# Bias tables and second-expert weight transposes moved into the first experts' stage, with the weights kept in DRAM between

**Profiler page.** The page is one execution under the profiler, slowest core; times in us unless marked ns, Lnnn a source line. Parts: engine busy times, 40 slices in busy tenths (PEclk is TensorE's granted clock), DMA queues, the critical chain, the costliest instruction groups (busy, mean ns, idle before and its releaser), DMA issues. The chain is left out here.

```text
span 2799.6 us, 34092 instructions
## 1 busy us (share of the span) xinstructions
PE 2355.8 (84%) x11509; PEld 1128.8 (40%) x11509; DVE 1768.8 (63%) x3372; ACT 1282.0 (46%) x1998; POOL 534.7 (19%) x719
## 2 busy tenths in 40 slices
PE   5999989999656578988888797889888797884998
PEld 3433344333445333444433434424443534343433
DVE  5676766767522557756657373667657474665898
ACT  3654546545222336654636254436647355361221
POOL 0000000000044333322223041523324031230000
PEclk9999999999778789999998898989999898997999
DMA  3000000000222232212130221232121221302343
GB/s 97 1 1 1 1 1 0 1 1 1 70 80 55 75 91 79 61 38 66 41 94 19 57 61 27 73 85 67 37 72 50 57 72 31 87 1 63 87 94 76
DMA packets 134670, 137.70 MB, mean 49 GB/s; under 512 B 28592, under 2 KB 106064, under 8 KB 132304
## 3 DMA queue, kind: packets, MB, share of 16 engines
q1 hardware_dynamic: 132464, 131.48, 17.6%
q0 software_dynamic: 2048, 4.20, 0.5%
HBM read 47.30 MB, written 17.04 MB: 23 GB/s over the span
## 5 line engine op out<-in xcount | busy, mean ns | idle before, releaser
L1497 ACT ACTIVATE work<-work 128x1024 f32<-128x1024 f32 (+24 forms) x304 | 281.2, 932 | 510.1 <-DVE work L1582 508.9
L1582 DVE TENSOR_TENSOR work<-ps,hid_tab 128x512 f32<-128x512 f32 (+30 forms) x768 | 352.6, 510 | 203.2 <-PE ps L1428 200.9
L1542 POOL TENSOR_TENSOR arena<-arena,score_tab 128x512 f32<-128x512 f32 (+27 forms) x384 | 360.9, 942 | 586.1 <-PE ps L1428 586.1
L1428 PE MATMUL ps<-arena,kron 64*128 64x512 f32 (+24 forms) x1216 | 319.6, 606 | 116.4 <-DMA arena<-xT 74.7
L564 ACT ACTIVATE ca_p<-ca_s,exp_shift 128x1024 f32<-128x1024 f32 x256 | 271.4, 1110 | 251.5 <-PE ca_s L507 251.5
L1438 PE MATMUL ps<-work,kron 128*64 128x512 f32 (+24 forms) x1216 | 306.4, 582 | 41.9 <-DVE mx L1592 30.7
L1414 PE MATMUL ps<-kT,qs 128*128 128x512 f32 (+7 forms) x768 | 302.3, 521 | 9.2 <-DVE stage L1562 5.4
L576 DVE TENSOR_TENSOR ca_acc<-ca_acc,ca_p 128x1024 f32<-128x1024 f32 x192 | 233.1, 1214 | 72.3 <-ACT ca_p L564 65.5
L507 PE MATMUL ca_s<-qT,kT 64*128 64x512 f32 x1024 | 259.4, 626 | 3.6 <-PEq L66 3.6
L518 PE MATMUL ca_o<-ca_p,V 128*64 128x512 f32 x1024 | 247.5, 605 | 0.0
L1453 PE MATMUL ps<-ident,arena 128*128 128x128 f32 x1152 | 205.7, 305 | 35.1 <-ACT arena L1509 20.9
(11 more groups left out here) (255 smaller groups left out, 3002.3 us busy)
## 6 DMA issues: line engine op xcount, KB each, us to landing
arena<-stage SPq DMA_DIRECT2D x80, 256.0 KB, 3.5
arena<-xT SPq DMA_DIRECT2D x80, 256.0 KB, 3.5
wb<-expert_weights SPq DMA_DIRECT2D x32, 512.0 KB, 6.3
queries<-arena SPq DMA_DIRECT2D x16, 512.0 KB, 3.5
stage<-queries SPq DMA_DIRECT2D x14, 512.0 KB, 4.3
arena<-stage SPq DMA_DIRECT2D x16, 224.0 KB, 3.1
arena<-xT SPq DMA_DIRECT2D x16, 224.0 KB, 3.2
arena<-stage SPq DMA_DIRECT2D x16, 192.0 KB, 2.9
```

The source lines that it names most:

```text
L1428: last = nc.tensor.matmul(hp(m, a)[:, 0:groups * w].rearrange("p (g w) -> p g w", g=groups), kron1[half, :], F(n)[half, :, :], start=True, ...
L1497: nc.scalar.activation(h2, h2, ACT.Gelu).then_inc(gelu_made, 1)
L1542: last = nc.gpsimd.tensor_tensor(f, f, score_tab[:, start:start + w], op=ALU.add)
L1582: last = nc.vector.tensor_tensor(hs(n)[:, a * BANK + i * w:a * BANK + i * w + w], hp(m, a)[:, i * w:i * w + w], hid_tab[:, start:start + w ...
```

**Starting point.**

| what | value |
|---|---|
| median of 3 runs | 2797.3 us (2793.45 to 2797.37) |
| profiled execution | 2801.53 us, span 2799.6 us |
| TensorE busy | 2355.8 us (84%) |
| VectorE busy | 1768.8 us (63%) |
| ScalarE busy | 1282.0 us (46%) |
| GpSimd busy | 534.7 us (19%) |
| hardware DMA queue | 131.48 MB, 17.6% of 16 engines |

**Task.**

```python
x = x + ga * L0_attn(layernorm(x)...)
x = x + gb * L0_ffn(layernorm(x)..., Wr, W1, b1, W2, b2)
x = x + ga * L1_attn(layernorm(x)...)        # inside:
    dist = abs(pos[None, :] - pos[:, None])
    kerple = -softplus(log_p) * log1p(softplus(log_a) * dist)
    hdn = gelu(concat([scores, kerple]) @ w1 + b1)
    scores = scores + kerple + (hdn @ w2 + b2)
x = x + gb * L1_ffn(layernorm(x)...)         # inside:
    logits = x @ router_weight.T
    gu = einsum('ech,eoh->eco', xe, gate_up_proj)     # 32 experts
    ye = einsum('eci,ehi->ech', silu(g) * u, down_proj)
    shared = silu(x @ shared_gate.T) * (x @ shared_up.T) @ shared_down.T
```

**Change tried.** The 46 small loads move from the end of the first experts' stage to a block near the start of the program, behind two loads of zeros that SyncE issues there. The six loads of the second experts' raw weights move from layer 1's second layer norm to layer 0's second layer norm, between the router's loads and the first experts' weights. The blocks `kerple_tables` and `prepare_second` go: their instructions stand in the first experts' stage, where TensorE transposes the raw weights after the routing counts and ScalarE, in place of VectorE, copies them out. SyncE then stores the transposed weights to DRAM (128 rows of 6,944 float32), and loads them in layer 1's second layer norm; the router waits for them. The small block that clears three tiles before the first experts goes too, its work joining the block near the start. Five of the result tiles and the gathered rows now lie in the space of the raw weights.

```diff
+class SecondRaw:
+    def load(self, sp, ins, raw_in):
+        sp.dma_start(self.gu[:, :, :], ins["L1_ffn_gate_up_proj"].rearrange("e o h -> o e h")).then_inc(raw_in, 16)
+        sp.dma_start(self.dn[:, :, :], ins["L1_ffn_down_proj"].rearrange("e h i -> h e i")).then_inc(raw_in, 16)
+        sp.dma_start(self.rw[:, :], ins["L1_ffn_router_weight"]).then_inc(raw_in, 16)
...
 def first_experts(...)
         @block.sync
...
+                if k == 0:
+                    sp.wait_ge(banked_out, sum(copies))
+                    sp.dma_start(second_dram, second.all[:, :]).then_inc(second_stored, 16)
...
-            loads(sp)
         @block.tensor
...
+            pe.wait_ge(raw_in, 96)
+            for n, (src, _) in enumerate(batches):
+                if n >= 2:
+                    pe.wait_ge(banked_out, sum(copies[:n - 1]))
+                for j, x in enumerate(src):
+                    size = x.shape[0]
+                    last = nc.tensor.transpose(Z[n % 2][:, j * P:j * P + size], x, ident[0:size, 0:size])
+                last.then_inc(banked, 1)
+            pe.wait_ge(tab_made, 1)
+            for to, lo, hi in table:
+                last = nc.tensor.matmul(to[:, 0:hi - lo], w1k[0:64, :], hid_tab[0:64, lo:hi], start=True, stop=True)
+            last.then_inc(multiplied, 1)
         @block.scalar
...
+            for n, (_, to) in enumerate(batches):
+                act.wait_ge(banked, n + 1)
+                for at, view in to:
+                    nc.scalar.activation(at, view(Z[n % 2]), ACT.Copy).then_inc(banked_out, 1)
...
-def prepare_second(core, ident, raw, raw_in, guT, dnT, rwT, sgT, suT, sdT):
...
 def route_second(...)
         @block.tensor
         def _(pe):
+            pe.wait_ge(second_in, 16)
...
-def kerple_tables(core, loaded, par, b1, b2, w1k, kron1, kron2, hid_tab, score_tab):
...
 def program(...)
...
                         for k in range(TOP0):
                             sp.dma_start(slot_x[k][0:HALF0, :].rearrange("(c p) d -> p c d", p=P),
                                          zero[:, :].unsqueeze(1).to_broadcast([P, HALF0 // P, D])).then_inc(slots_zeroed, 16)
+                        sp.wait_ge(zeroed, 3)
+                        load_kerple(core, sp, *kerple)
 
                     @block.vector
                     def _(dve):
                         dve.wait_ge(weights_in, 48)
+                        for t in (kron1, kron2, w1k):
+                            nc.vector.memset(t[:, :], 0.0).then_inc(zeroed, 1)
...
+                def load_experts(sp):
+                    m0.load_router(sp, ins, router_in)
+                    raw.load(sp, ins, raw_in)
+                    m0.load(sp, ins, experts_in)
...
+                def load_second(sp):
+                    sp.wait_ge(second_stored, 16)
+                    sp.dma_start(second.all[:, :], second_dram).then_inc(second_in, 16)
```

More of the change, by code:

```diff
@@ L619, with __init__, part @@
 HALF0 = E0 * CAP0
+NPAIR = E1 // 2
+class SecondWeights:
+    COLS = 4 * NPAIR * I1 + NPAIR * D + E1 + 2 * SI + 2 * D
+    def __init__(self, core, c):
+        self.all = core.sbuf(c, "second", [P, self.COLS])
+        at = 0
+        def part(cols):
+            nonlocal at
+            at += cols
+            return self.all[:, at - cols:at]
+        self.guT = part(4 * NPAIR * I1).rearrange("p (m s e i) -> p m s e i", s=2, e=2, i=I1)
+        self.dnT = part(NPAIR * D).rearrange("p (m h) -> p m h", h=D)
+        self.rwT, self.sgT, self.suT = part(E1), part(SI), part(SI)
+        self.sdT = part(2 * D).rearrange("p (a h) -> p a h", h=D)
@@ new lines, with __init__, batches @@
+class SecondRaw:
+    def __init__(self, core, c):
+        self.gu, self.dn = core.sbuf(c, "gu", [P, E1, D]), core.sbuf(c, "dn", [P, E1, I1])
+        self.rw, self.sd = core.sbuf(c, "rw", [E1, D]), core.sbuf(c, "sd", [P, SI])
+        self.sg, self.su = core.sbuf(c, "sg", [P, 2, D]), core.sbuf(c, "su", [P, 2, D])
+    def load(self, sp, ins, raw_in):
+        sp.dma_start(self.gu[:, :, :], ins["L1_ffn_gate_up_proj"].rearrange("e o h -> o e h")).then_inc(raw_in, 16)
+        sp.dma_start(self.dn[:, :, :], ins["L1_ffn_down_proj"].rearrange("e h i -> h e i")).then_inc(raw_in, 16)
+        sp.dma_start(self.rw[:, :], ins["L1_ffn_router_weight"]).then_inc(raw_in, 16)
+        sp.dma_start(self.sg[:, :, :], ins["L1_ffn_shared_gate"].rearrange("(a p) h -> p a h", p=P)).then_inc(raw_in, 16)
+        sp.dma_start(self.su[:, :, :], ins["L1_ffn_shared_up"].rearrange("(a p) h -> p a h", p=P)).then_inc(raw_in, 16)
+        sp.dma_start(self.sd[:, :], ins["L1_ffn_shared_down"]).then_inc(raw_in, 16)
+    def batches(self, to):
+        out = []
+        for k in range(NPAIR // 2):
+            out.append(([self.gu[:, 4 * k + e, :] for e in range(4)],
+                        [(to.guT[:, 2 * k + a, :, :, :], lambda z, a=a: z[:, 256 * a:256 * a + 256].rearrange(
+                            "h (e s i) -> h s e i", e=2, s=2)) for a in range(2)]))
+        for k in range(NPAIR // 4):
+            out.append(([self.dn[:, 8 * k + 2 * e:8 * k + 2 * e + 2, :].rearrange("p a i -> p (a i)") for e in range(4)],
+                        [(to.dnT[:, 4 * k:4 * k + 4, :], lambda z: z[:, :].rearrange("p (a h) -> p a h", a=4))]))
+        out.append(([self.sg[:, 0, :], self.sg[:, 1, :], self.su[:, 0, :], self.su[:, 1, :]],
+                    [(to.sgT, lambda z: z[:, 0:SI]), (to.suT, lambda z: z[:, SI:2 * SI])]))
+        out.append(([self.sd[:, 0:P], self.sd[:, P:SI], self.rw[:, :]],
+                    [(to.sdT, lambda z: z[:, 0:SI].rearrange("p (a h) -> p a h", a=2)),
+                     (to.rwT, lambda z: z[:, SI:SI + E1])]))
+        return out
@@ L630, in __init__, with load_router @@
         self.W2, self.b2 = sb("m0_w2", [P, E0 * F0 // P, D]), sb("m0_b2", [P, E0 * D])
-    def load(self, sp, ins, router_in, experts_in):
-        nc = sp
+    def load_router(self, sp, ins, router_in):
         sp.dma_start(self.Wr[:, :], ins["L0_ffn_Wr"]).then_inc(router_in, 16)
@@ L637, in load @@
         sp.dma_start(self.trash[:, :], ins["const_trash"]).then_inc(router_in, 16)
+    def load(self, sp, ins, experts_in):
         sp.dma_start(self.W1[:, :, :], ins["L0_ffn_W1"].rearrange("e p f -> p e f")).then_inc(experts_in, 16)
@@ L640, in load, with first_experts @@
         sp.dma_start(self.b2[:, :], ins["L0_ffn_b2"].rearrange("(a e) d -> a (e d)", a=1).to_broadcast([P, E0 * D])).then_inc(experts_in, 16)
-def first_experts(core, X, xT, ident, tri, ones, gate_fm, m0, slot_x, slot_y, router_in, experts_in, slots_zeroed, loads):
+def first_experts(core, X, xT, ident, tri, ones, gate_fm, m0, slot_x, slot_y, router_in, experts_in, slots_zeroed, kerple, raw, second, second_dram, raw_in, second_stored):
     nc, ins = core.nc, core.ins
-    (logits_made, act_step, dve_step, pick_made, counts_made, spread_made, back_made, rows_made, gate_rows_made, b1_in,
+    kerple_in, par, b1k, b2k, w1k, kron1, kron2, hid_tab, score_tab = kerple
+    (banked, banked_out, kerple_act, kerple_dve, tab_made, multiplied, logits_made, act_step, dve_step, pick_made, counts_made, spread_made, back_made, rows_made, gate_rows_made, b1_in,
      index_made, scattered0, scattered1, xs_in0, xs_in1, xs_in2, xs_in3, turned, turned_out, h_made, g_made,
      y_made, y_copied, y_stored0, y_stored1, y0_in, y1_in0, y1_in1, y1_in2, y1_in3, mixed) = core.signals(
-        "logits_made act_step dve_step pick_made counts_made spread_made back_made rows_made gate_rows_made b1_in "
+        "banked banked_out kerple_act kerple_dve tab_made multiplied logits_made act_step dve_step pick_made counts_made spread_made back_made rows_made gate_rows_made b1_in "
         "index_made scattered0 scattered1 xs_in0 xs_in1 xs_in2 xs_in3 turned turned_out h_made g_made "
@@ L675, in first_experts @@
         G = [core.sbuf(c, "g", [P, CAP0]) for _ in range(GRING)]
-        ys = [core.sbuf(c, "ys", [P, 3, D]) for _ in range(NU)]
-        yg = [core.sbuf(c, "yg", [P, TT, D]) for _ in range(TOP0)]
+        spare = raw.dn[:, :, :].rearrange("p e i -> p (e i)")
+        ys = [spare[:, 3 * D * i:3 * D * i + 3 * D].rearrange("p (c d) -> p c d", d=D) for i in range(5)]
+        ys = [core.sbuf(c, "ys", [P, 3, D]) for _ in range(NU - 5)] + ys
+        yg = [raw.gu[:, k * TT:(k + 1) * TT, :] for k in range(TOP0)]
         psl = core.psum(c, "logits", TT * E0)
@@ L680, in first_experts @@
         Z = [core.psum(c, "z", BANK) for _ in range(2)]
-        Hp = [core.psum(c, "hp", CAP0) for _ in range(2)]
-        Yp = [core.psum(c, "yp", 3 * D) for _ in range(2)]
+        ab = core.sbuf(c, "ab", [P, 2])
+        ex = core.sbuf(c, "ex", [P, 2])
+        Hp = [core.psum(c, "hp", BANK) for _ in range(2)]
+        Yp = [core.psum(c, "yp", BANK) for _ in range(2)]
+        table = [(Hp[0], 0, BANK), (Hp[1], BANK, 2 * BANK), (Yp[0], 2 * BANK, TABLE)]
+        batches = raw.batches(second)
+        copies = [len(to) for _, to in batches]
         block = c.enter_context(nc.Block())
@@ L747, in _ @@
```

(193 more changed lines are left out.)

**Estimate beforehand.** Short serial stretches between blocks, each ending with its slowest stream, SyncE's issuing included, were taken as the bound. Removed blocks -26, small loads +22.5, raw weights +14.5 gave +11 us: 2808 us, range 2799 to 2817.

**After the run.** Run time stayed within half a per cent, up by 0.42%.

The changed kernel took 2810.27 us (median of 8 runs, 2801.06 to 2813.22) against 2797.34 us before (8 runs, 2792.65 to 2802.3). The ratio is 1.0042, with a 95% interval of 1.0027 to 1.0057: slower by 11.7 us (0.0042 x 2797.3), between 7.6 and 15.9.

The account below looks back on a forecast made before the run.

Parts of the forecast that it names:

- The block that makes the bias tables goes: Between layer 1's first layer norm and projection: removing the table block saves about 11.8 us, a 0.7 us barrier left.
- The block that transposes the second experts' weights goes: Between layer 1's second layer norm and router: about 13.5 us go, if the stored weights are there by 2545 us.
- The small block that cleared three tiles goes: Before layer 0's first experts: one small block less gives about 1 us.
- The moved instructions cost nothing: First experts' stage: moved instructions should fit into the wait for scattered rows and cost nothing.
- The small loads hold the barrier near the start: Block near the start: 46 small loads at 0.43 us and a gap each add 21 to 24 us.
- The raw weights, queued ahead, delay the last issue of layer 0's second layer norm: Layer 0's second layer norm: raw weights' 13.7 us of issuing starts the routing later, plus 14 to 15 us.
- The sum, plus 11 us: Whole kernel: -26 + 22.5 + 14.5, or +11 us, so 2808 us; slower by over 0.2% had chance 0.80.
- The way to the other side: Both barriers: raw weights don't prolong last issue, small loads fill waits; 10 us added, 16 gained; faster by over 0.2%: 0.09.

Follow-up runs that it names:

- the three experiments: Changed kernel with 46 small loads issued in layer 0's first attention block (2783.47 us), last load issued after the layer norm's barrier (2797.0 us), or both edits (2773.18 us).

**Why the prediction was right.**

The main cause of the slowdown is that the change made SyncE issue loads in two blocks whose barriers then waited for its last issue (a block ends only when every engine has left it, SyncE with its issues too): 25.4 us for the 46 small loads near the start and 13.0 us for the second experts' raw weights in layer 0's second layer norm, against about 26 us that it saved elsewhere. Moving only SyncE's issues past those two barriers, with all computation and all bytes kept, brought 2810.27 us down to 2773.18 us, 0.9912 of the kernel before (0.9879 to 0.9945). The prediction was 2808 us, slower, from a sum of minus 26 (two blocks and a small one removed), plus 22.5 (small loads) and plus 14.5 (raw weights).

- **The block that makes the bias tables goes, minus 11.8 us: right.** Layer 1's first layer norm with that block took 26.42 us, and 15.00 us without: 11.42 us.
- **The block that transposes the second experts' weights goes, minus 13.5 us, if the stored weights arrive in time: right.** From the start of layer 1's second layer norm to the router's first matmul it took 28.12 us, and 14.66 us after: 13.46 us. The one load of the stored weights took 10.7 us to land, within the layer norm.
- **The small block that cleared three tiles goes, minus 1 us: right.** From the end of layer 0's attention to the start of the next layer norm it took 2.04 us before (736.85 to 738.89), and 0.69 us after (760.73 to 761.42).
- **The moved instructions cost nothing, since they fit into the wait for the scattered rows: right.** They ended at 824.21 us, and the rows that TensorE was to transpose next came at 836.06. From the router's first matmul to VectorE's last bias add the stage took 131.36 us before, 130.53 us after, and 130.1 to 130.7 us in the three experiments. That is the sum of two small effects, neither of which the prediction named: the first rows came 44.73 us after the router's first matmul, against 44.01 us before, and from there to the last bias add it took 85.80 us in the changed kernel and in all three experiments, against 87.35 us. In the first of these parts TensorE was busy for 24.33 us, against 13.70 us; in the second its granted clock was 0.98 of 2.4 GHz, against 0.95. What made either effect was not tested.
- **The small loads hold the barrier near the start, plus 21 to 24 us: right in kind, a little small.** The start of the first projection went from 41.07 to 66.49 us, 25.42 us. The term counted 46 issues at 0.46 us, 21.2 us. It left out 3.2 us at the start: the first two issues took 4.10 us, right behind the two transfers of zeros, where two such issues took 0.9 us further on, and 0.81 us in the run that issued them in the attention. (That the transfers of zeros held them is likely, but no run moved those alone.) It left out 1.0 us at the end: the projection started 1.76 us after SyncE's last issue, against 0.79 us before. With the small loads issued in the first attention instead, the projection started at 41.70 us and the kernel took 2783.47 us, 0.9942 of the kernel before.
- **The raw weights, queued ahead, delay the last issue of layer 0's second layer norm, plus 14 to 15 us: right in kind, a little large.** The stretch went from 16.89 to 29.91 us, 13.02 us. The raw weights took 13.64 us to issue (763.36 to 777.00), and the last load then hung 11.67 us, as it had before (11.78 us). The prediction called the queue ahead of it full; the runs show that an issue hangs right behind large loads (that of the hidden biases took 10.04 us there, and 0.38 us after the hang), not how full a queue is. With the last load alone issued past the barrier the stretch took 19.36 us and the kernel 2797.0 us, 0.9998 of the kernel before.
- **The sum, plus 11 us: right.** The terms as measured give -11.42 - 13.46 - 1.35 + 25.42 + 13.02 = +12.2 us; the ratio gives +11.7 us (7.6 to 15.9). That the sum came so close is in part luck: of its two errors in size, 2.9 us too little for the small loads and 1.5 us too much for the raw weights, one took back half of the other.
- **The way to the other side, 2781 us, did not occur.** It was that the queue would take the raw weights without holding the last issue any longer, and that the small loads would issue in waits that exist already. The layer norm's engines were done at 775.30 us and its barrier opened after 790.10; near the start VectorE stood 28.12 us at the barrier.

What the sum left out is about as large as what one profile can settle. The spans of the two profiled executions differ by only 3.4 us, since the stretches that the sum does not count were shorter after: layer 1's attention by 4.49 us, the first experts' stage by 2.80 us, layer 0's attention by 1.5 us. Layer 1's attention, whose code did not change, took 1585.45 us before, 1580.96 us after, and 1584.07, 1578.62 and 1581.25 us in the experiments, so its part is spread between executions. The time after the last expert unit is a steadier gain: from VectorE's last bias add to the last row of X it took 29.90 us before and 26.86 us after (26.4 to 27.0 us in the experiments). Before, SyncE issued the small loads beside that gather. No run put them back there alone, so that this is the reason is only argued. With these 3.0 us the sum would be +9.2 us, still within the interval.

The Trainium skill's page "DMA: Bandwidth & Descriptors", section "Issuing engines are not separate DMA queues", says that the sequencer's time to start a DMA is usually small relative to the DMA itself. For a single load the trace agrees: one of 2 KB took 0.42 us to issue, of 1.6 us from issue to landing. But the issues of one engine follow one another, and 46 of them held SyncE, and the barrier with it, from 40.24 to 64.73 us.

**What to carry to other kernels.**

When loads are moved to where "the queues are idle", read where the issuing stream stands relative to the next barrier: here an issue took about 0.46 us even for a few bytes, and up to 11.67 us where large transfers had been issued just before it, and a barrier that waits for the issue turns that into time of every engine. Put such issues into a block that is long for other reasons; here the same 46 loads cost about 25 us in a block of 4 us, and nothing measurable beside an attention of 695 us. Before pricing a wait as "bandwidth", move only the last issue past the barrier: the bytes stay, and the difference is what the barrier cost.

**What the runs showed of the hardware.**

The same 3.56 MB came in very different times as they were cut. As six raw loads, mostly in pieces of 512 and 256 bytes, they took 13.7 us to issue in the kernel before, with the first transpose at 2546.54 us, 16.1 us after the first issue. As one load of 128 rows of 27,776 bytes they took 0.34 us to issue and 10.7 us to land. No run separates the number of loads from the size of the pieces. The view of DMA issues of the changed kernel shows the store and the load; its last column is us from issue to landing:

```profile
second_weights<-second SPq DMA_DIRECT2D x1, 3472.0 KB, 15.5
second<-second_weights SPq DMA_DIRECT2D x1, 3472.0 KB, 10.7
```

The Trainium skill's page "DMA: Bandwidth & Descriptors", section "Anatomy of one DMA — SWDGE (gpsimd) path", fits 2.0 us plus the bytes at 436 GB/s for GpSimd's DMAs; for this load an estimate by that page is 10.2 us. The load, issued by SyncE and not by GpSimd, took about 0.5 us more. Writing the same bytes took 15.5 us, hidden here behind the scattering of the second half's rows.
